# The next batch's first norm moved into the end of the turn, and constant products left out of later turns

### What is the reference?

```python
x = x + L0_xattn(_layernorm(x), ctx, ctx, ...)      # scores, two masks, softmax, values, projection
x = x + L0_ffn(_layernorm(x), Wg, bg, W1, b1, W2, b2)
x = x + L1_xattn(_layernorm(x), ctx, ctx, ...)
x = x + L1_ffn(_layernorm(x), W_r, W_k, W_v, mu_r, mu_k)

# L0_ffn
probs = sigmoid(x_flat @ Wg + bg)
weights = probs * (probs > 0.5)
h = relu(einsum('td,edh->eth', x_flat, W1) + b1)    # 8 experts, 128 -> 512 -> 128
expert_out = einsum('eth,ehd->etd', h, W2) + b2
combined = einsum('te,etd->td', weights, expert_out)
```

### What does the change do?

Batches from 2 on get times of their own (`TURN`, `TURN_NEXT`): the key stack at position 51 of the turn before, the norm's centring at 57 and its variance at 60 of the turn before, then the query product at position 0, its scaling at 1 and the query at 2 of the turn itself, with the stack's transfers from position 3. The scores stay at positions 18 to 22. Batch 1 keeps the old times (`TURN_0`). The 12 constant products stay in the turn of batch 1 alone among the first attentions. The next to last turn moves out of the loop, as it has no next batch.

```diff
-NEXT_MASK = FIRST["project"] + 1
+FILL_NEXT = dict(count=44)
+TURN_0 = dict(keys=0, mean0=0, var0=3, scale0=6, query=7, by_query=(18, 19, 21, 22), turn_max=26, by_key=(32, 33, 35, 36),
+              values=39, project=43, mean1=47, var1=50, scale1=53, logits=55)
+TURN = dict(scale0=1, query=2, by_query=(18, 19, 21, 22), turn_max=26, by_key=(32, 33, 35, 36),
+            values=39, project=43, mean1=47, var1=50, scale1=53, logits=55)
+TURN_NEXT = dict(count=44, keys=51, mean0=57, var0=60)
...
+def first_steps(f, a1):
+
+    if a1 is None:
+        return ()
+    if f is None:
+        return ((0, FIRST), (1, FILL_NEXT))
+    if isinstance(f, int) and f == 0:
+        return ((1, TURN_0), (2, TURN_NEXT))
+    return ((a1, TURN),) if last_batch(a1) else ((a1, TURN), (a1 + 1, TURN_NEXT))
...
-    with eng.Fori(3, B - 1) as b:
+    with eng.Fori(3, B - 2) as b:
         turn(b, b + 1, b - 1, b - 2)
+    turn(B - 2, B - 1, B - 3, B - 4)
...
         def turn(f, a1, a2, a3):
             for at_pos in range(POSITIONS):
+                for b, times in first_steps(f, a1):
+                    if at_pos == times.get("keys"):
+                        stack_keys(at[0], b)
+                    if at_pos == times.get("count", POSITIONS) + 2:
+                        stack_mask(at[0], b)
+                    if at_pos == times.get("query", POSITIONS) + 1:
+                        stack_queries(at[0], b, f is None)
...
-            if at_pos == FIRST["mean0"]:
+            if at_pos == times.get("mean0"):
                 wait_past(pe, s_gz, b)
-            attention(at[0], ln[0], FIRST, at_pos, b, 0 if isinstance(b, int) and b == 0 else IDLE_BY_QUERY)
-            second_norm(at[0], ln[1], FIRST, at_pos, b, at[0].misc, at[0].misc2)
+            attention(at[0], ln[0], times, at_pos, b, IDLE_BY_QUERY if times is TURN_0 else 0)
+            if "mean1" in times:
+                second_norm(at[0], ln[1], times, at_pos, b, at[0].misc, at[0].misc2)
```

More of the change, by code:

```diff
@@ L360, in turn @@
             for at_pos in range(POSITIONS):
-                if a1 is not None:
[L362 to L369, removed]
+                for b, times in first_steps(f, a1):
[5 more added lines that the diff above has]
+                        stack_queries(at[0], b, f is None)
+                    if at_pos == times.get("turn_max", POSITIONS) + 1:
+                        stack_max(at[0], b)
+                if a1 is not None:
                     if f is None and at_pos == LATE_KEYS:
@@ L372, in turn @@
                         store_keys(1)
-                    if at_pos == FIRST["turn_max"] + 1:
-                        stack_max(at[0], a1)
                     if f is None and at_pos == FIRST["values"]:
@@ L624, in turn @@
                         turn_gates(f)
+                for b, times in first_steps(f, a1):
+                    first_attention(at_pos, b, times)
                 if a1 is not None:
-                    first_attention(at_pos, a1)
                     if f is None and at_pos == 0:
@@ L647, in attention @@
         def attention(c, n, times, at_pos, b, idle):
-            if at_pos == times["mean0"]:
+            if at_pos == times.get("mean0"):
                 ln_centre(n, b, c.misc)
-            if at_pos == times["var0"]:
+            if at_pos == times.get("var0"):
                 ln_var(n, b, c.misc2)
-            if at_pos == times["scale0"] - 1:
+            if at_pos == times.get("scale0", 0) - 1:
                 query(c, n, b)
+            if "by_query" not in times:
+                return
             for u in range(4):
@@ L673, in second_norm, with first_attention @@
                 ln_var(n, b, var_bank)
-        def first_attention(at_pos, b):
-            if isinstance(b, int) and b == 1 and at_pos == 0:
+        def first_attention(at_pos, b, times):
+            if isinstance(b, int) and b == 1 and at_pos == times.get("mean0"):
                 pe.wait_ge(s_ld["x"], 32)
-            if isinstance(b, int) and b == 0 and at_pos == FIRST["count"]:
+            if at_pos == times.get("count"):
                 count_masked(b)
-            if at_pos == NEXT_MASK and not last_batch(b):
-                count_masked(b + 1)
-            if at_pos == FIRST["mean0"]:
+            if at_pos == times.get("mean0"):
                 wait_past(pe, s_gz, b)
-            attention(at[0], ln[0], FIRST, at_pos, b, 0 if isinstance(b, int) and b == 0 else IDLE_BY_QUERY)
-            second_norm(at[0], ln[1], FIRST, at_pos, b, at[0].misc, at[0].misc2)
-            if at_pos == FIRST["logits"]:
+            attention(at[0], ln[0], times, at_pos, b, IDLE_BY_QUERY if times is TURN_0 else 0)
+            if "mean1" in times:
+                second_norm(at[0], ln[1], times, at_pos, b, at[0].misc, at[0].misc2)
+            if at_pos == times.get("logits"):
                 logits(b)
@@ L838, in attention @@
         def attention(c, n, times, at_pos, b, alone):
-            if at_pos == times["mean0"] + 1:
+            if at_pos == times.get("mean0", POSITIONS) + 1:
                 square(n, b, c.misc)
-            if at_pos == times["var0"] + 1:
+            if at_pos == times.get("var0", POSITIONS) + 1:
                 inverse_root(n, b, c.misc2)
-            if at_pos == times["query"] + 1:
+            if at_pos == times.get("query", POSITIONS) + 1:
                 split_query(c, b, alone)
+            if "by_query" not in times:
+                return
             if at_pos == times["turn_max"] + 1:
@@ L862, in turn @@
                         keep_query_weights(0)
-                    attention(at[0], ln[0], FIRST, at_pos, a1, f is None)
+                    for b, times in first_steps(f, a1):
+                        attention(at[0], ln[0], times, at_pos, b, f is None)
                     if f is None and at_pos == LATE_KEYS + 1:
@@ L869, in turn @@
                         load_second_weights(0)
-                    if at_pos == FIRST["mean1"] + 1:
+                    times = first_steps(f, a1)[0][1]
+                    if at_pos == times["mean1"] + 1:
                         square(ln[1], a1, at[0].misc)
-                    if at_pos == FIRST["var1"] + 1:
+                    if at_pos == times["var1"] + 1:
                         inverse_root(ln[1], a1, at[0].misc2)
-                    if at_pos == FIRST["scale1"] + 1:
+                    if at_pos == times["scale1"] + 1:
                         split_xn(a1)
-                    if at_pos == FIRST["logits"] + 1:
+                    if at_pos == times["logits"] + 1:
                         gate_exp(a1)
@@ L1122, in attention @@
         def attention(c, n, times, at_pos, b):
-            if at_pos == times["scale0"]:
+            if at_pos == times.get("scale0"):
                 scale_query(c, n, b)
-            if at_pos == times["query"]:
+            if at_pos == times.get("query"):
                 query(c, n, b)
-            if at_pos == times["query"] + 1:
+            if at_pos == times.get("query", POSITIONS) + 1:
                 split_query(c, b)
+            if "by_query" not in times:
+                return
             for u in range(4):
@@ L1159, in turn @@
                         mask_now(a1)
[L1160 to L1163, removed]
+                    for b, times in first_steps(f, a1):
+                        if times is not FIRST and at_pos == times.get("count", 0) - 4:
+                            mask_now(b)
+                        if times is not FIRST and at_pos == times.get("count", POSITIONS) + 1:
+                            mask_rows(b)
                     if f is None and at_pos == 1:
@@ L1172, in turn @@
                         mask_rows(a1)
-                    attention(at[0], ln[0], FIRST, at_pos, a1)
-                    second_norm(ln[1], FIRST, at_pos, a1, at[0].misc)
-                    if at_pos == FIRST["scale1"] + 1:
+                    for b, times in first_steps(f, a1):
+                        attention(at[0], ln[0], times, at_pos, b)
+                    times = first_steps(f, a1)[0][1]
+                    second_norm(ln[1], times, at_pos, a1, at[0].misc)
+                    if at_pos == times["scale1"] + 1:
                         split_xn(a1)
-                    if at_pos == FIRST["logits"]:
+                    if at_pos == times["logits"]:
                         gate_logits(a1)
-                    if at_pos == FIRST["logits"] + 1:
+                    if at_pos == times["logits"] + 1:
                         gates(a1)
@@ L1229, in turn @@
                         add_expert(f, FFN[at_pos - GATED_LATE][1])
[L1230 to L1233, removed]
+                for b, times in first_steps(f, a1):
+                    if at_pos == times.get("query"):
+                        stack_values(at[0], b)
+                if a2 is not None and at_pos == SECOND["query"]:
+                    stack_values(at[1], a2)
                 for e in set_up_now(ROUND_SECOND, f, a1, at_pos):
```

### Where does the old version spend its time?

One profiled execution on the slowest core, in us unless ns is written; L12 is line 12 of the kernel. 1 busy time (PEld: TensorE's weight loads), 2 busy tenths in 40 slices (PEclk: granted clock), 3 DMA queues, 4 the chain that ended last, 5 costly groups with the idle time before them and its releaser, 6 DMA issues.

```text
span 446.0 us, 9119 instructions
## 1 busy us (share of the span) xinstructions
PE 410.3 (92%) x3244; PEld 363.5 (82%) x3244; DVE 308.6 (69%) x608; ACT 200.0 (45%) x453; POOL 61.5 (14%) x92
## 2 busy tenths in 40 slices
PE   4989999999999999999998999899999999998985
PEld 2776798788888897889788978898888888877864
DVE  3643655667776689668876888588867796675554
ACT  2012635453645364536444554546453645452222
POOL 0000412240112010300130113011201111112000
PEclk9988999999999999999999999999999999999999
DMA  7683350105020502150025003410332031000200
GB/s 223 136 280 101 77 130 4 38 21 71 7 56 10 74 7 49 29 73 7 20 59 71 6 7 69 60 13 8 71 45 29 6 65 29 11 23 1 35 16 12
DMA packets 25546, 22.87 MB, mean 51 GB/s; under 512 B 10736, under 2 KB 24112, under 8 KB 25008
## 3 DMA queue, kind: packets, MB, share of 16 engines
q1 hardware_dynamic: 23792, 16.57, 20.7%
q10 hardware_dynamic: 1728, 5.94, 4.0%
HBM read 8.25 MB, written 2.10 MB: 23 GB/s over the span
## 4 chain that ended last, share of the span: by engine, by line
issue 38%; PE 32%; DVE 8%; DMA 7%; POOL 6%; ACT 6%; SPq 2%; POOLq 1%; DVEq 0%; ACTq 0%
DMA att_q_stack<-att_q_split 4%; POOL experts_sum L1223 4%; PE hidden L555 2%; PE expert_out L570 2%; PE att_misc L514 2%; PE expert_out L572 2%; PE expert_out L571 2%; PE hidden L557 2%; PE hidden L556 2%; POOL att_v_stack L1215 2%; PE att_scores L486 2%; ACT reluH L819 1%; DMA att_q_stack<-att_negmax_T 1%; PE hidden L592 1%; PE att_scores L519 1%
## 5 line engine op out<-in xcount | busy, mean ns | idle before, releaser
L819 ACT ACTIVATE reluH<-hidden 128x512 fp32r<-128x512 f32 x128 | 75.3, 594 | 98.1 <-PE hidden L557 96.4
L1073 DVE SCALAR_TENSOR_TENSOR reluL<-hidden,reluH 128x512 fp32r<-128x512 f32 x128 | 87.2, 686 | 34.1 <-ACT reluH L819 33.4
L555 PE MATMUL hidden<-ffn_xnH,w1H 128*128 128x256 f32 (+1 forms) x256 | 86.4, 337 | 0.4 <-DVE ffn_xnL L1048 0.4
L1223 POOL TENSOR_TENSOR experts_sum<-experts_sum,rows 128x256 f32<-128x256 f32 x48 | 35.2, 734 | 284.2 <-DVE rows L1092 284.2
L556 PE MATMUL hidden<-ffn_xnL,w1H 128*128 128x256 f32 (+1 forms) x256 | 71.9, 281 | 0.0
L557 PE MATMUL hidden<-ffn_xnH,w1L 128*128 128x256 f32 (+1 forms) x256 | 71.9, 281 | 0.0
L570 PE MATMUL expert_out<-reluH,w2H 128*128 128x256 f32 x224 | 68.8, 307 | 0.0
L572 PE MATMUL expert_out<-reluH,w2L 128*128 128x256 f32 x224 | 63.0, 281 | 0.0
L571 PE MATMUL expert_out<-reluL,w2H 128*128 128x256 f32 x224 | 63.0, 281 | 0.0
L555 PEld LDWEIGHTS hidden<-ffn_xnH,w1H 128*128 128x128 f32 x256 | 48.5, 190 | 3.1 <-issue 0.4
L556 PEld LDWEIGHTS hidden<-ffn_xnL,w1H 128*128 128x128 f32 x256 | 48.6, 190 | 1.5
(11 more groups left out here) (160 smaller groups left out, 785.6 us busy)
## 6 DMA issues: line engine op xcount, KB each, us to landing
att_q_stack<-att_q_split SPq DMA_DIRECT2D x46, 128.0 KB, 4.4
att_q_stack<-mask_rows SPq DMA_DIRECT2D x10, 512.0 KB, 4.8
att_exp<-w_dram ACTq DMA_DIRECT2D x3, 1024.0 KB, 5.6
att_k_stack<-k_parts SPq DMA_DIRECT2D x90, 16.0 KB
weights_staged<-w_dram ACTq DMA_DIRECT2D x1, 1024.0 KB, 11.3
outT_dram<-x SPq DMA_DIRECT2D x8, 128.0 KB, 4.2
x<-xT_dram ACTq DMA_DIRECT2D x1, 896.0 KB, 5.9
rows<-ctxT_dram SPq DMA_DIRECT2D x2, 256.0 KB, 4.4
```

Of the source, the lines that this page charges most:

```text
L555: nc.tensor.matmul(o, w1H[:, e, cols], row(xnH, b % 2), start=True, stop=False)
L819: nc.scalar.activation(rH[e % 2][:, c:c + 2, :].rearrange("p k c -> p (k c)"), hp[c // 2][:, :], ACT.Relu).then_inc(s_rH, 1)
L1073: nc.vector.scalar_tensor_tensor(rL[e % 2][:, c:c + 2, :].rearrange("p k c -> p (k c)"), hp[c // 2][:, :], 0.0, rH[e % 2][:, c:c + 2, :].r ...
L1223: nc.gpsimd.tensor_tensor(acc[:, :], acc[:, :], yt, ALU.add).then_inc(s_acc, 1)
```

### What were the times without the change?

| | before |
|---|---|
| time, median of 3 | 447.93 us (447.38 to 449.52) |
| time of the profiled execution | 447.81 us |
| its span | 446.0 us |
| TensorE matmul (PE) busy | 410.3 us (92%), 3244 products |
| TensorE weight load (PEld) busy | 363.5 us (82%) |
| VectorE (DVE) busy | 308.6 us (69%) |
| ScalarE (ACT) busy | 200.0 us (45%) |
| GpSimd (POOL) busy | 61.5 us (14%) |
| mean granted TensorE clock | 0.992 |

### What was expected?

TensorE was taken to bound the middle turns. 15.0 us gained over six turns, plus most of the logarithm wait's 1.2, against 1.8 us of new waits: net 14.4 us, 433.5 us, range 430 to 438.5.

### What happened to the run time?

The edit saved 3.7% of the run time.

The changed kernel takes 431.75 us (median of 4, 431.12 to 432.54) against 447.98 us before: ratio 0.9634, 95% interval 0.9604 to 0.9663, or 16.2 us less. The profiled execution took 432.54 us with a span of 430.8 us.

What follows compares the result with a forecast made beforehand.

Steps and rivals of the forecast that it cites:

- TensorE bounds the middle turns, and the start of the scores is set by the stack: Middle turns: TensorE is busy almost throughout; ready for the first scores at 194.97 us, it starts them at 197.47.
- The stack goes out some 3.4 us sooner and lands 1 us ahead of need: First attention's query stack: issue at 188.3 instead of 191.73 us, landing at about 194.0, ahead of TensorE at 194.97.
- 2.50 us a turn, 15.0 us in all: Before the first attention's scores: constant products and stack wait go, gaining 2.50 us in each of 6 turns, 15.0 us.
- The query's wait for the logarithm, 1.2 us in all, goes: Query product: its wait for the logarithm, 1.2 us over 5 turns, mostly goes.
- The norm's products only move, and new waits cost 0.3 us a turn: Norm's products move at no gain; new waits for the norm and the second attention's stack cost 0.3 us a turn.
- a loss of 1.8 us: Sum of the estimated new waits for the norm and the second attention's stack, 0.3 us a turn.
- The products compute nothing, so their time is useless: The 12 constant products before the first scores compute nothing; with the wait, TensorE does nothing useful for 2.50 us.
- The slower case I named: Turn seams: norm queues behind gates and experts, TensorE waits over 2.5 us at six seams; about 450 us; slower 0.04.

### Why was the prediction right, and which step of it fell short?

The main cause of the 16.2 us is that the query stack now lands before TensorE needs it, so that neither the wait for it nor the constant products ahead of it are needed. Before, TensorE was ready for the first scores at 194.97 us and started them at 197.47; after, they follow the product ahead of them by 0.11 us. That is some 2.5 us in each of six turns. The other changes to a turn nearly cancel.

- **TensorE bounds the middle turns, and the start of the scores is set by the stack.** Right. With the products taken out of the kernel before and nothing moved, the wait grew from 0.9 to 2.3 us, and the one turn at full clock took 45.99 us against 46.03. In the changed kernel with the products put back there was no wait for the stack at the first attention's scores, and the products' 1.43 us stood in the open.
- **The stack goes out some 3.4 us sooner and lands 1 us ahead of need.** The stack is in time; the reserve was larger. The issue was 3.24 us ahead of the moment at which TensorE was ready for the scores (191.73 to 194.97) and is 6.45 ahead now, 3.2 us sooner; and the transfers, now alone, are over at about 186.7 us, 3.8 us after the issue, for scores at 189.34; before, with the second attention's beside them, the scores could start 5.7 us after it. The forecast had the early transfers run alone but left the time they take at 5.7 us (188.3 to 194.0), so it set the reserve too small.
- **2.50 us a turn, 15.0 us in all.** The main term, right: from the expert's product ahead of them to the scores it takes 0.12 us (232.66 to 232.78) where it took 2.60 (240.90 to 243.50), 2.48 us less in this turn.
- **The query's wait for the logarithm, 1.2 us in all, goes.** Right: none is left between 100 and 375 us.
- **The norm's products only move, and new waits cost 0.3 us a turn.** This step fell short twice, and the two misses nearly cancel. The wait for x was put at nothing and is worth 0.86 us in the turn of 232.13, and 3.9 us in all (4.8 before, 0.9 after): the norm's and the query's products now run while VectorE finishes x. The new waits were put at 0.3 us a turn and come to about 1.0: with 2.48 us gained at the scores, 0.86 at x and 0.23 at the logarithm, the turn should have shrunk by 3.57 us, and it shrank by 2.59. About half of that 1.0 is a wait that the forecast did not name: at 226.32 VectorE had first waited 0.55 us for ScalarE's piece of the early query, and the weight load of the experts' next first product waited 0.48 us for VectorE (3.7 us of such waits from 100 to 375 us). It comes with the query's five steps, as the kernel with only the norm early has 0.2 us of it in all. About 0.3 us is the second attention's stack, as forecast, and 0.2 us the second attention's variance product waiting for ScalarE. The net of all this, near nothing in place of a loss of 1.8 us, is most of why the time was 431.75 us and not the 433.5 forecast; that the two misses balanced was luck.
- **The products compute nothing, so their time is useless.** This was said of the wrong thing. Their result is unused, but before the change they kept TensorE at work while the stack was on its way. Leaving them out alone made the kernel slower, 464.2 us, because TensorE then waited 2.3 us at the first scores of each turn, and behind five of six such waits its granted clock fell to 0.50, for 3 to 14 us. The forecast did not need this, as the stack comes early with the same change; as a reason it was missing. The slower case I named, in which the norm queues behind gates and experts at the seam of two turns and TensorE waits over 2.5 us there, did not occur: in the changed kernel from 100 to 375 us a variance product's wait for ScalarE was 0.2 us at most, and with the products put back the kernel took 439.5 us.

By steps, in the order in which they can be made: the norm early, with products and the late query, gave 441.7 us (6.1 less than the 447.8 of its runs before); the query 5 steps sooner gave 439.5 us (2.2 less); the products out gave 431.75 us (7.7 less). Between the scores of batch 1 and the second attention's scores in the turn of the last experts, where all edits act, the profiles give 5.0, 4.2 and 6.7 us, 15.9 together (319.24 us before, 314.29, 310.06, 303.33 after). The first two steps divide differently by time and by profile because of the rest of the program: outside that stretch the profile with only the norm early is 1.6 us shorter than the one before, and the one with the query sooner too is 1.0 us longer. Their clocks differ there. Before, it fell to 0.50 or a little above at 24 to 28 and at 34 to 38 us; with only the norm early it fell at 24 to 28 alone; with the query sooner it fell at 32 to 38 and again at 402 to 406. Why it fell at one place and not at another is open.

The steps are not a sum that can be taken in any order. Without the query's step the products cannot be left out: that kernel took 470.1 us. Not shown is how short a wait would have to be for the clock to hold. In the six turns the runs have waits for the stack of up to about 1.2 us with no fall, and waits of 2.3 to 2.6 us with a fall behind ten of twelve. Outside the turns the length of one wait does not decide it: in the kernel before, the clock fell at 34 us after waits of 1.17 and 0.23 us between few products, and in the changed kernel it held after one of 1.52 us at 22.56.

### What carries over to other kernels?

Products whose result nobody reads may be there to bridge a wait. Before taking them out, find what ends the wait behind them, and make that come sooner first: then, and only then, they are pure cost. When a chain is to be started sooner, see also which idle stretch of the bounding engine the moved work can fill, which other work shares its transfers, and whose work the chain now delays on the engines that it passes through: here it cost TensorE some 0.5 us a turn through VectorE.

### What did the runs show of the hardware?

Two or so microseconds of idle TensorE were dear out of proportion. With only the constant products left out of the kernel before, TensorE waited 2.3 us in each turn where 1.43 us of products and a wait of 0.9 us had stood, and the products behind the wait ran at 1.2 GHz for up to 14 us (granted clock 0.50, from 156 to 170 us). The stretch with the six turns took 19.0 us longer (338.24 us against 319.24). The same wait at the same place did not always do it: after the one that ended at 208.24 the clock stayed at 1.00. The changed kernel, which has no such wait and no products either, kept 1.00 from 100 to 375 us, so it is the idle time and not the lack of those products that lowers the clock in the turns. At its start and end every kernel here has stretches of partly idle TensorE, and there the clock could fall behind shorter waits too: the changed kernel's was 0.50 from 396 to 398 us, behind waits of 0.95, 0.25 and 0.56 us.

Two groups of three transfers into the stacks slowed each other. In the kernel with the norm early, the query late and the products kept, both groups were issued together and kept the transfer engines busy for about 6 us; the first group's reader started 5.75 us after the first issue (233.31 to 239.06). With the query alone moved five steps sooner the groups ran apart, and the first group's traffic was over 3.5 us after its first issue (229.96 to 233.5).
